# A merged transformer kernel: expert outputs combined by diagonal matmuls, logits from raw rows, unrolled expert loops

## What was changed

Several places change together. The gates become diagonal matrices, made on ScalarE, and TensorE adds the two gathered copies of each row tile, each multiplied by its diagonal, to the last tile's matmul in one accumulation; VectorE adds the sum to x. The routers transpose x as it is, take the logits from it, and correct them by the mean (with the column sums of the gate weights) and the inverse deviation; ScalarE makes the normalized rows. The expert loop is written out over the eight experts, and the first counts are read earlier. The group norm takes its statistics by bn_stats from the accumulators and applies scale and shift in one pass, on ScalarE and VectorE. The first stage loads the context by batch, makes the first tanh in two halves, and makes two of the eight phase copies on ScalarE. The memory's masked matmuls move to other places in the order, and the RMS norm multiplies by its weights ahead of the inverse root.

```diff
+        gdiag = arena_b[:, NQ * 2 * D:NQ * 2 * (D + P)].rearrange("p (q k t) -> p q k t", q=NQ, k=2)
...
+        PHASED = (1, 2, 4, 5, 6, 8)
+
+        def phases(q, k):
+            return (ctxP[:, k, 2 * q:2 * q + 2, :, 0:NWIN].rearrange("p b r n -> p b n r"),
+                    ctxT[:, k, 2 * q:2 * q + 2].rearrange("p b (n r) -> p b n r", r=STRIDE))
...
-            return (eng.value_load(meta[0:1, 0, bass.ds(e, 1)], min_val=1, max_val=4),
-                    eng.value_load(meta[0:1, 1, bass.ds(e, 1)], min_val=0, max_val=NT_MAX - 1))
-
-        def all_tiles(eng, tile):
-
-
-            with eng.Fori(0, 2) as half:
-                counts = [tile_counts(eng, half * SLOTS)]
-                for s in range(SLOTS):
-                    def ahead():
-                        if s + 1 < SLOTS:
-                            counts.append(tile_counts(eng, half * SLOTS + (s + 1)))
-                    nt, first = counts[s]
-                    with eng.Fori(0, nt) as t:
-                        tile(s, half, first + t, ahead)
+            return (eng.value_load(meta[0:1, 0, e:e + 1], min_val=1, max_val=4),
+                    eng.value_load(meta[0:1, 1, e:e + 1], min_val=0, max_val=NT_MAX - 1))
+
+        def all_tiles(eng, tile, known=None):
+
+
+            counts = [known or tile_counts(eng, 0)]
+            for e in range(E):
+                def ahead():
+                    if e + 1 < E:
+                        counts.append(tile_counts(eng, e + 1))
+                nt, first = counts[e]
+                with eng.Fori(0, nt) as t:
+                    tile(e, first + t, ahead)
...
-            for q in range(NQ):
+            for b in range(2):
+                sp.dma_start(ctxT[:, :, b], ctx_cols[:, :, b]).then_inc(sem(f"ctx{b}_in"), 16)
+            sp.dma_start(x[:, 1:], x_rows[:, 1:]).then_inc(sem("x_in"), 16)
+            sp.dma_start(mask_sb[:], mask_in).then_inc(sem("mask_in"), 16)
+            for q in range(1, NQ):
                 for k in range(KT):
                     sp.dma_start(ctxT[:, k, 2 * q:2 * q + 2], ctx_cols[:, k, 2 * q:2 * q + 2])\
                       .then_inc(sem(f"ctxT_in{q}"), 16)
-                if q == 0:
-                    sp.dma_start(x[:, 1:], x_rows[:, 1:]).then_inc(sem("x_in"), 16)
-                    sp.dma_start(mask_sb[:], mask_in).then_inc(sem("mask_in"), 16)
-
...
                 sp.wait_ge(sem(f"meta{l}"), 1)
+                known = tile_counts(sp, 0)
                 sp.wait_ge(sem(f"scattered{l}"), 16 * 2 * NQ)
...
-                if 1 <= n < 1 + NQ * KT:
-                    q, k = (n - 1) // KT, (n - 1) % KT
+                if n in PHASED:
+                    q, k = 1 + PHASED.index(n) // KT, PHASED.index(n) % KT
                     pool.wait_ge(sem(f"ctxT_in{q}"), 32)
-                    pool.tensor_copy(ctxP[:, k, 2 * q:2 * q + 2, :, 0:NWIN].rearrange("p b r n -> p b n r"),
-                                     ctxT[:, k, 2 * q:2 * q + 2].rearrange("p b (n r) -> p b n r", r=STRIDE))\
-                        .then_inc(sem("phase_ready"), 1)
+                    pool.tensor_copy(*phases(q, k)).then_inc(sem("phase_ready"), 1)
...
+            act.wait_ge(sem("txt_mm"), 2)
+            act.activation(txs[:, 0].rearrange("p k t -> p (k t)"), bank[TB[0][1]][:], ACT.Copy)\
+               .then_inc(sem("txs0_ready"), 1)
...
+            act.wait_ge(sem("pool_const"), 3)
+            for b in range(2):
+                act.wait_ge(sem(f"ctx{b}_in"), 16)
+            for k in range(KT):
+                ins = act.activation(*phases(0, k), ACT.Copy)
+            ins.then_inc(sem("phase0_ready"), 1)
...
-            for n in range(NQ * PAIRS):
+            act.wait_ge(sem("h_first"), 1)
+            act.activation(pairs_h[0][:, 0], pairs_h[0][:, 0], ACT.Tanh)
+            act.wait_ge(sem("h_dve"), 1)
+            act.wait_ge(sem("h_pool"), 1)
+            act.activation(pairs_h[0][:, 1], pairs_h[0][:, 1], ACT.Tanh).then_inc(sem("h_tanh"), 1)
+            for n in range(1, NQ * PAIRS):
...
+            def rows_norm(l, n):
+
+                for q in range(NQ):
+                    act.wait_ge(sem("nmean_ready"), l + 1)
+                    act.activation(ln[:, q, :], x[:, q, :], ACT.Identity, bias=nmean[:, q:q + 1],
+                                   scale=rstd[:, q:q + 1]).then_inc(sem("ln_ready"), 1)
+
             lnT_half(2)
+            rows_norm(0, 2)
+            act.wait_ge(sem("gd_ready"), 1)
+            act.activation(ge[:], gd[:], ACT.Exp).then_inc(sem("ge_ready"), 1)
...
+            def gate_diagonals(l):
+                act.wait_ge(sem("gw_ready"), l + 1)
+                for q in range(NQ):
+                    for c in range(2):
+                        ins = act.activation(gdiag[:, q, c, :], W("ident"), ACT.Copy, scale=gw[:, q, c:c + 1])
+                ins.then_inc(sem("gdiag_ready"), 1)
...
+            for k in range(KT):
+                act.wait_ge(sem("gsh_ready"), k + 1)
+                for b2 in range(k, 2):
+                    for q in range(NQ):
+                        b = 2 * q + b2
+                        ins = act.activation(oT[:, k, b * S:(b + 1) * S], bank[RB[k][b2]][:, q * S:(q + 1) * S],
+                                             ACT.Identity, bias=gsh[:, k, b:b + 1], scale=gsc[:, k, b:b + 1])
...
+                    for l in range(2):
+                        for kt in range(KT):
+                            ins = pe.matmul(bank[1][:, 2 * KT * S + l * E:2 * KT * S + (l + 1) * E], C("ones"),
+                                            V(f"gw{l}", KT, 32)[:, kt, 0:E], start=(kt == 0), stop=(kt == KT - 1))
...
+                if i == 2 * NQ - 1:
+                    pe.wait_ge(sem("mem_norm"), 1)
+                    pe.wait_ge(sem("sc_shift"), 6)
+                    for h in range(2):
+                        ins = pe.transpose(bank[5][:, h * P:(h + 1) * P],
+                                           mpr[:, 4 * h:4 * h + 4, :].rearrange("p b n -> p (b n)"), ident)
+                    ins.then_inc(sem("mp_tr"), 1)
...
-                warm(8, 5)
+                warm(8, 4)
+                for q in range(NQ):
+                    pe.wait_ge(sem("xr_ready"), NQ * l + q + 1)
+                    for kt in range(KT):
+                        ins = pe.transpose(bank[kt][:, q * P:(q + 1) * P], x[:, q, kt * P:(kt + 1) * P], ident)
+                ins.then_inc(sem("tr_ready"), 1)
+                for half in ("lnT0_ready", "lnT1_ready"):
+                    pe.wait_ge(sem(half), k + 1)
+
+                g = V(f"gw{l}", KT, 32)
                 if l == 0:
                     pe.wait_ge(sem("ptm_ready"), 1)
-                    pe.wait_ge(sem("qv_ready"), 2)
-                    for q in range(NQ):
-                        ins = pe.matmul(bank[MB[q // 2]][:, (q % 2) * D:(q % 2 + 1) * D], ptm[:, q, :],
-                                        qv[:, q // 2, :], start=True, stop=True)
-                    ins.then_inc(sem("mem_mm"), 1)
-                ln_transpose(k, n)
-                for half in ("lnT0_ready", "lnT1_ready"):
-                    pe.wait_ge(sem(half), k + 1)
-
-                g = V(f"gw{l}", KT, 32)
-                for kt in range(KT):
-                    for q in range(NQ):
-                        ins = pe.matmul(bank[7][32 * q:32 * q + 32, 384:384 + P], g[:, kt, :],
-                                        lnT[:, kt, q * P:(q + 1) * P], start=(kt == 0), stop=(kt == KT - 1),
-                                        skip_group_check=True)
+                for q in range(NQ):
+                    for kt in range(KT):
+                        ins = pe.matmul(bank[5][:, q * E:(q + 1) * E], lnT[:, kt, q * P:(q + 1) * P], g[:, kt, 0:E],
+                                        start=(kt == 0), stop=(kt == KT - 1))
                 ins.then_inc(sem("lg_mm"), 1)
-                pe.wait_ge(sem("lgT_ready"), l + 1)
-                pe.transpose(bank[5][:, 0:P], lgT[:], ident).then_inc(sem("lg_tr"), 1)
                 warm(5, 4)
...
-                warm(12, 4)
-
+                if l == 0:
+                    pe.wait_ge(sem("qv_ready"), 2)
+                    for q in range(NQ):
+                        ins = pe.matmul(bank[MB[q // 2]][:, (q % 2) * D:(q % 2 + 1) * D], ptm[:, q, :],
+                                        qv[:, q // 2, :], start=True, stop=True)
+                    ins.then_inc(sem("mem_mm"), 1)
+                else:
+                    warm(12, 4)
+
+                pe.wait_ge(sem(f"meta{l}"), 1)
+                known = tile_counts(pe, 0)
+                pe.wait_ge(sem("ln_ready"), 4 * (n + 1))
                 pe.wait_ge(sem("pick"), l + 1)
                 for kt in range(KT):
                     for q in range(NQ):
                         ins = pe.matmul(bank[0][:, kt * P:(kt + 1) * P], ln[:, q, kt * P:(kt + 1) * P], pick[:, q, :],
                                         start=(q == 0 and kt == 0), stop=(q == NQ - 1), skip_group_check=True)
```

(205 more changed lines are left out.)

111 lines of the change are left out of this document (53 added, 58 removed).

## What the kernel has to compute

```python
h = tanh(txt_proj[:, None, :, :] + feat_proj[:, :, None, :] + b)   # 8 x 64 x 256 x 256 values
rho = einsum('bftd,d->bft', h, w); att = softmax(masked rho)       # then gates w_s, b_s of the attended text
x = x + w_s * features + b_s
x = x + softmax(q k) v @ W_out                                     # 16 heads over 64 rows
x = x + sum_e we * (silu((x1 * x2) @ wg + bg) @ w3 + b3)           # 8 experts, top 2 of the logits
x = x + rmsnorm(h + rmsnorm(memory))                               # memory from windows of the context
x = x + groupnorm((q k * decay) v) @ Wout
x = x + sum_e we * (gelu(x @ w1 + b1) @ w2 + b2)                   # 8 experts, top 2
```

## The kernel as it stood

| what | value |
|---|---|
| median of 3 runs | 632.05 us (631.61 to 632.61) |
| profiled execution | 633.2 us, its span 631.4 us |
| TensorE matmuls | 515.9 us busy, 82% of the span |
| TensorE weight loads | 389.0 us |
| VectorE | 357.0 us |
| ScalarE | 313.8 us |
| GpSimd | 255.6 us |
| chain that ended last | TensorE 46%, GpSimd 18%, VectorE 12%, issue 10%, ScalarE 9%, DMA 4% |

### Profiler output for the unedited kernel

How to read it: one execution, slowest core, us unless ns; L and a number is a source line. 1 busy time by engine, 2 the same in 40 slices (tenths; PEclk the granted TensorE clock), 3 DMA queues, 4 the chain that set the end, 5 groups by cost and what they waited for, 6 DMA issues and landing times.

```text
span 631.4 us, 12710 instructions
## 1 busy us (share of the span) xinstructions
PE 515.9 (82%) x4812; PEld 389.0 (62%) x4813; DVE 357.0 (57%) x639; ACT 313.8 (50%) x312; POOL 255.6 (40%) x164
## 2 busy tenths in 40 slices
PE   7678868878896588897778999994796688999994
PEld 6344444444453255545678998993644477998993
DVE  4997779769977973776643342445666450110114
ACT  1899999999999996344210102110120103234230
POOL 2999778759767961123080000015201131000004
PEclk9899989989998999999899999998798669999999
DMA  8400100010009902903225437368000014644113
GB/s 315 206 2 2 67 1 2 3 67 1 1 17 365 352 3 83 434 11 133 112 83 210 166 130 305 141 230 304 17 2 3 0 43 149 227 178 173 42 42 100
DMA packets 24812, 74.45 MB, mean 118 GB/s; under 512 B 1984, under 2 KB 19392, under 8 KB 21952
## 3 DMA queue, kind: packets, MB, share of 16 engines
q0 software_dynamic: 3840, 44.13, 18.5%
q1 hardware_dynamic: 17184, 25.97, 11.9%
q10 hardware_dynamic: 3744, 3.74, 1.7%
HBM read 57.57 MB, written 16.25 MB: 117 GB/s over the span
## 4 chain that ended last, share of the span: by engine, by line
PE 46%; POOL 18%; DVE 12%; issue 10%; ACT 9%; DMA 4%; SPq 1%; ACTq 0%; POOLq 0%; DVEq 0%
PE bank L1011 9%; POOL arena_a L383 7%; POOL arena_s L383 6%; PE bank L1027 5%; PE bank L1047 5%; PE bank L1035 5%; ACT arena_a L507 5%; PE bank L755 4%; ACT arena_s L507 3%; DVE arena_s L1255 3%; PE bank L707 2%; PE bank L673 2%; PE bank L884 2%; POOL expert_rows L414 1%; DMA arena_b<-expert_out,rid 1%
## 5 line engine op out<-in xcount | busy, mean ns | idle before, releaser
L507 ACT ACTIVATE arena_a<-arena_a 128x4096 f32<-128x4096 f32 x32 | 113.9, 3603 | 2.5 <-POOL arena_a L383 2.4
L507 ACT ACTIVATE arena_s<-arena_s 128x4096 f32<-128x4096 f32 x32 | 114.2, 3603 | 0.1
L1255 DVE TENSOR_TENSOR arena_s<-bank,arena_c 128x2048 f32<-128x2048 f32 x64 | 91.5, 1483 | 21.2 <-PE bank L755 21.2
L755 PE MATMUL bank<-arena_a,wz 128*32 128x256 f32 x1024 | 68.5, 416 | 39.4 <-ACT arena_a L507 25.7
L1255 DVE TENSOR_TENSOR arena_a<-bank,arena_c 128x2048 f32<-128x2048 f32 x64 | 91.3, 1482 | 14.1 <-PE bank L755 14.1
L383 POOL TENSOR_TENSOR arena_s<-arena_b,arena_c 128x1536 f32<-128x1536 f32 x32 | 88.1, 2760 | 22.8 <-PE bank L755 22.8
L383 POOL TENSOR_TENSOR arena_a<-arena_b,arena_c 128x1536 f32<-128x1536 f32 x32 | 87.9, 2761 | 19.9 <-PE bank L755 16.8
L1429 DVE COPY arena_c<-bank 128x256 f32<-128x256 f32 x26 | 11.0, 425 | 121.0 <-PE bank L990 119.5
L755 PEld LDWEIGHTS bank<-arena_a,wz 128*32 128x32 f32 x1024 | 35.1, 119 | 71.4 <-ACT arena_a L507 31.9
L361 POOL TENSOR_TENSOR token<-mhalf 128x1 f32<-128x1 f32 x14 | 2.7, 190 | 173.0 <-DVE arena_c L1442 125.9
L755 PE MATMUL bank<-arena_s,wz 128*32 128x256 f32 x1024 | 60.8, 381 | 13.2 <-ACT arena_s L507 13.2
(11 more groups left out here) (245 smaller groups left out, 820.7 us busy)
## 6 DMA issues: line engine op xcount, KB each, us to landing
arena_s<-e_in POOLq DMA_DIRECT2D x4, 2694.0 KB, 10.9
arena_a<-e_in POOLq DMA_DIRECT2D x4, 2694.0 KB, 9.7
arena_s<-e_in POOLq DMA_DIRECT2D x4, 2180.0 KB, 9.0
arena_a<-e_in POOLq DMA_DIRECT2D x4, 2180.0 KB, 8.5
expert_rows<-zeros SPq DMA_DIRECT2D x2, 2560.0 KB, 15.9
expert_out<-zeros SPq DMA_DIRECT2D x2, 2560.0 KB, 19.7
arena_c<-ws_in SPq DMA_DIRECT2D x4, 1024.0 KB, 6.0
expert_out<-arena_c ACTq DMA_DIRECT2D x24, 128.0 KB, 1.7
```

The lines of the kernel that those rows point to most:

```text
L507: act.activation(hj, hj, ACT.Tanh).then_inc(sem("h_tanh"), 1)
L755: ins = pe.matmul(bank[0][32 * g:32 * g + 32, 0:T], wz[:, k, 31 - j:63 - j], pairs_h[n % AHEAD][:, g // 2, 2 * u + g % 2, k, :], start=(j ...
L1255: ins = dve.tensor_tensor(h[:, b2, xs], bc(text, 1, nx), bc(features(p, jj, b2, xs, slice(0, KT)), 3, T), ALU.add)
```

## A guess before measuring

The kernel was taken as a chain of stages, summed stage by stage: gains 3 + 5.5 + 4 + 2 + 3.5 + 3 + 1.7, about 22.7 us, less 2 for diagonal tiles, giving 611 us, range 603 to 621.

## On the chip

Run time went down by 2.6%.

The changed kernel takes 616.16 us (median of 4 runs, 614.24 to 616.55); the kernel before took 632.33 us beside it (4 runs, 631.61 to 633.18). The ratio is 0.9738, 95% interval 0.9714 to 0.9762. The profiled execution took 614.24 us, its span 612.4 us, so it is the fastest of the four.

A forecast was written before the change was run, and what follows sets the result against it.

The forecast's parts named there:

- the first stage: Kernel start to 238 us: half-tile first tanh, ordered loads and two copies moved to ScalarE gain about 3 us.
- the routers: Layer norm statistics to top-2: logits from raw x gain 5.5 us in the first router, about 4 in the second.
- the loops: Expert loops: unrolling removes table loads before Gelu in the second half of the experts, about 3 us over both layers.
- the diagonals: Eight diagonal tiles, made by ScalarE before the first expert tile's activations, cost 2 us.
- early counts: Expert counts read ahead of the scatter save SyncE about 1 us in each layer, 2 in the sum.
- Cold code: Unrolled expert code fetched cold on five engines pays some 1.5 us on most of 25 tiles, near 636 us; slower 0.03.
- the 4.4 us: First router, layer norm statistics to top-2: about 4.4 us remain of 9.9 us once logits come from raw x.
- The group norm: Copies and squares over 512 columns go, and half the out-projection leaves the second variance's path: about 3.5 us gained.
- The combine: After the final gather: two matmuls remain of 1.00 us of multiply-adds, about 0.4 us gained at the end.
- the 1.7 us: Gain from combining the gathered rows in both layers, with the shorter RMS norm after layer 0: 1.7 us.

## Review

### Why the prediction was right in its sum, and where its terms were off

I forecast 611 us in a range of 603 to 621 us; the kernel takes 616.16 us, a gain of 16.2 us where I had 21. The direction was right, and most of the terms are there. That the sum came so near is partly luck: by the traces the first stage and the routers were 5.2 us too high, the loops and the diagonals 3.5 us too low, and TensorE's clock, which I had not counted, took 3 us in the profiled execution.

**The main cause.** The gain comes from three parts, the expert loops above all, and not from the combine by diagonal matmuls, as far as the times can tell. With the run-time loop over two halves and its late reading of the expert counts put back alone, the kernel took 624.27 us, 7.7 us more by the ratios to the kernel before; with the routers' logits of normalized rows put back, 620.25 us, 4.9 us more; with the old group norm put back, 618.93 us, 3.5 us more. With the combine put back on VectorE it took 616.30 us, 0.1 us more. The four add up to 16.2 us of the 16.6 us that the ratio of 0.9738 means on 632.33 us; each is uncertain by some 3 us, so the agreement is closer than the runs can vouch for. The group norm's share is the least certain of these by time alone (ratio 0.9793, interval 0.9750 to 0.9835, against 0.9714 to 0.9762); its stage in the traces is 3.7 to 6.1 us shorter.

**The loops, forecast at 3 us for table loads and 2 us for early counts: more than that, and mostly the counts.** Before, SyncE needed 2.07 us from the landed scatter to the load of the first rows in the first layer and 1.78 us in the second; now 0.36 and 0.33 us. That is 3.2 us. The second half of the experts cost 1.3 us more in the first layer (87.07 us of expert tiles before, 85.79 us now) and 2.0 us in the second (82.71 us before, 80.72 us in the executions of the changed loop at full clock). Only the 2.0 us are table loads. In the first layer ScalarE still waited 4.86 us for TensorE after its table load, and what held the tiles up was TensorE: it read its counts at the head of the second half and stood idle for 1.31 us. So of 6.5 us that the traces show, 4.5 us are counts read at a loop's head, where I had the larger share in table loads of both layers. With the early counts alone undone the kernel took 619.73 us, 1.9 us more by the ratios, which by time alone is not clear of the changed kernel. Where the rest up to 7.7 us comes from, if it is more than noise, is not shown. In the profiled execution with the old loop the clock fell for longer behind the wait for rows: the next matmuls took 6.59 us, in the changed kernel 5.23 us, at full clock 3.83 us. But the kernel before waited as long and took 3.83 us. The Trainium skill ("ScalarE: Activation LUTs", What ACT_TABLE_LOAD costs) gives about 1283 ns for a table load; the traces agree with 1.28 us. They also show that what a tile of the second layer pays for one is less, about 0.8 us (8.08 instead of 7.25 us), since it runs while TensorE is still making the tile's first sums.

**Cold code cost next to nothing.** I had named unrolled code that is fetched cold as the way to a slower kernel, at 1.5 us on most tiles. In the written-out loops the tiles follow at 9.41 us in the first layer, first passes included, as before, and at 7.25 us in the second. One tile of the first layer takes 9.73 us, in all six profiled kernels with the loop written out and in neither with the loop over halves; VectorE begins its part there 0.3 us late, and the profile does not show why. The Trainium skill ("Runtime: NRT & Kernel Launch", Instruction fetch mechanics) says that instruction fetch is sequential and mostly hidden and that a taken branch out of the loaded pages stalls; no run here shows such a stall, unless those 0.3 us are one, which stays open.

**The routers, forecast at 5.5 and 4 us, gave 3.1 and 3.5 us** (from the end of the out-projection to the row indices 15.9 and 15.5 us before, 12.8 and 12.0 us after). The mechanism was right: statistics and inverse root no longer stand ahead of the transposes. What failed is the 4.4 us that I left for the way to the first top-2: it takes 6.6 us, since 16 matmuls of 8 columns, each with its own 128x128 weights, took 2.40 us there (1.94 us at full clock, in the second router), where the old form took 0.7 us in the first router at full clock and 1.1 us in the second at half clock; and the counting matmuls behind them took 1.67 us, where the first router of before had 0.87 us. The granted clock over the first router and the first expert tile was 0.78 and then 0.79 in the changed kernel, 0.88 and 0.92 before.

**The group norm, forecast at 3.5 us, gave 3.5 us by time and 3.7 to 6.1 us by stage.** The out-projection as one block of 16 matmuls took 5.2 to 6.7 us in the executions, and begins when both halves are nearly ready.

**The first stage, forecast at 3 us, gave 0.7 us. This step failed.** I counted the half tile, the reordered loads and two copies less on GpSimd, and moved those copies onto ScalarE without charging them. ScalarE bounds the stage, and the two copies, 2.05 us, stand right ahead of its first tanh: 17.96 us before, 17.87 us after. The copy of the transposed rows ahead of them also began 0.56 us later than before, at 15.29 us. What remains is less waiting for GpSimd later on. With the two copies put back on GpSimd, the first tanh began 1.06 instead of 2.58 us after the copy of the transposed rows, but ScalarE then waited for GpSimd, whose pair sums with copies (3.7 us) are slower than ScalarE's tanh (3.5 us). The last pair of tanh was 0.66 us later there, in an execution in which the rows had landed 0.87 us later: neither place for the copies is clearly the better one.

**The combine, forecast at 0.4 us at the end: the other way, by 0.5 us.** I set 1.00 us of multiply-adds against two matmuls and forgot the start. After the last gather's issue TensorE began 3.20 us later and VectorE 2.70 us (3.02 to 3.20 us in the six profiled kernels with the combine on TensorE, 2.70 and 2.71 us in the two with it on VectorE), and the matmuls with the hand-over took 1.17 us against 1.04 us. In the first layer the combine on TensorE takes 0.7 us off the kernel before, from the last store before the gather to the statistics' inverse root (16.95 instead of 17.65 us), and 1.3 us off the changed kernel with the combine put back; the RMS norm takes 1.4 us more off. So the 1.7 us that I had for all of it is about what the sum came to.

**The diagonals, forecast to cost 2 us, cost nothing that shows.** ScalarE made them in 2.4 us and the second layer's first activations came that much later, but TensorE still waited 1.84 us for the rows after that tile. Whether they cost something by way of the clock stays open: behind that wait it fell in five of the six profiled kernels with diagonals, and in neither of the two without.

**What the sum left out: TensorE's clock.** In the second layer, the profiled changed kernel lost 1.4 us in its second tile (5.23 us for 32 matmuls that take 3.83 us at full clock), and in the first layer 1.55 us (3.52 instead of 1.97 us for 8 matmuls); the profiled kernel before lost neither. The terms at their measured size, with the group norm at 6.1 us, less these 3 us come to about 18.5 us, and the two profiled executions differ by 19.0 us. The medians differ by 16.2 us, since the profiled execution of the changed kernel was 1.9 us faster than its median and that of the kernel before 0.9 us slower.

### What to carry to other kernels

A run-time loop costs what its head does on the critical path: counts read behind a wait or between two passes, and a table load that comes back in a later pass; read early and write the loop out where the bodies are few. Moving work off one engine is charged to the engine that receives it, and if that one bounds the stage, nothing is gained. Before giving a last step to another engine, compare when each begins after the data land, not only how long it works.

### What the runs showed of the hardware that I had not expected

The same matmuls ran at either clock level in different executions, in places where no code differed. Windows of the changed kernel in the second layer's first tiles (stretch, length, busy time and count of TensorE, weight loads, VectorE, ScalarE, GpSimd, granted clock, DMA share, GB/s):

```profile
507.00:509.00 2.00, 1.28 (x6) 0.77 (x5) 0.00 (x0) 0.17 (x1) 0.00 (x0) 1.00 0.10 35
509.00:511.00 2.00, 0.89 (x5) 0.84 (x6) 0.41 (x1) 0.00 (x0) 0.00 (x0) 1.00 0.26 66
511.00:513.00 2.00, 1.09 (x5) 0.70 (x5) 0.44 (x2) 0.00 (x0) 0.62 (x2) 0.72 0.22 66
513.00:515.00 2.00, 2.00 (x11) 2.00 (x11) 0.00 (x0) 0.57 (x2) 0.16 (x1) 0.50 0.98 223
```

and of the kernel with the combine on VectorE, at the same work, though with no diagonals to make ahead of it:

```profile
511.00:513.00 2.00, 1.10 (x6) 0.62 (x4) 0.00 (x0) 0.00 (x1) 0.00 (x0) 1.00 0.18 66
513.00:515.00 2.00, 0.67 (x4) 0.65 (x5) 0.19 (x1) 0.00 (x0) 0.00 (x0) 1.00 0.20 66
515.00:517.00 2.00, 1.03 (x6) 0.61 (x6) 0.65 (x2) 0.00 (x0) 0.41 (x2) 1.00 0.24 70
517.00:519.00 2.00, 2.00 (x20) 2.00 (x20) 0.00 (x0) 0.94 (x4) 0.38 (x1) 1.00 0.91 209
```

In both TensorE is busy about half of the 6 us ahead of the tile, waiting for rows. In one the clock then falls to 0.50, which is 1.2 GHz, and the next 32 matmuls take 5.23 us; in the other it stays at 1.00, 2.4 GHz, and they take 3.83 us. The kernel with the phase copies on GpSimd has the changed kernel's code in all that follows the first stage, and kept the clock up too. Its chain:

```profile
511.97 3.83 PE bank L1125 x32
```

Four places did this: the first attention's out-projection (1.92 to 3.24 us for 8 matmuls), the second attention's (5.2 to 6.7 us for 16), and the tile behind the wait for rows in each layer. Each is worth 1 to 3 us, which is also the size by which single executions of one kernel differ (2.3 us among the four of the changed kernel, 4.1 us with the phase copies on GpSimd); that the one makes the other is likely and not shown. Stages compared at the same clock level tell more than totals. Whether the phase copies on GpSimd change how often the clock falls, as its three runs near 612.4 us and one at 616.24 us might suggest, stays open.
